# The step inputs of the next scan direction are made three states earlier, in one of two buffers that take turns

## The edit

`dtu` and `tmp` are replaced by two buffers `work[0]` and `work[1]`. Direction k has its step inputs in `work[k % 2]`; the other is scratch. `step_input` of the next direction is issued in states 12, 13 and 14, one tile in each, between scan 1 and scan 2 of that state and ahead of `outputs`; state 15 has none. The three ScalarE copies that start the sum of the next image (`start_sum`), which stood one each in states 12, 13 and 14 of an image's last direction, stand all three in state 15, between the decays of tiles 1 and 2.

```diff
-        dtu = sb("dtu", [P, CT, L])
+        work = [sb(f"work_{i}", [P, CT, L]) for i in range(2)]
...
-        tmp = sb("tmp", [P, CT, L])
...
-        ROW_N, DT_N, SUM_N, FOLD_N = 6, 8, 4, 2
+        ROW_N, DT_N, SUM_N, FOLD_N, INPUT_N = 6, 8, 4, 2, 12
...
+        def step_buf(k):
+
+            return work[k % 2]
+
+        def scratch(k):
+
+            return work[1 - k % 2]
+
+        def rest_of(k):
+
+            return step_buf(k)[:, CT - 1, :]
...
             def start_sum(b, j):
                 act.wait_ge(u_ready, b * CT + (j + 1))
-                act.activation(tmp[:, j, :], u[:, j, :], ACT.Copy, scale=dsum[:, j:j + 1]).then_inc(acc_init, 1)
+                act.wait_ge(*emptied(("b", b - 1, K - 1, N - 1, len(columns(b - 1)) - 1)))
+                act.activation(scratch(0)[:, j, :], u[:, j, :], ACT.Copy, scale=dsum[:, j:j + 1]).then_inc(acc_init, 1)
...
-                if k == K - 1 and n - (DT_N + CT + 1) in range(CT) and after:
-                    start_sum(b + 1, n - (DT_N + CT + 1))
+                if k == K - 1 and n == N - 1 and after:
+                    for j in range(CT):
+                        start_sum(b + 1, j)
...
             def step_input(b, k, j):
 
                 dve.wait_ge(dt_read, dt_use(b * K + k, j, NH - 1) + 1)
                 if k == 0 and b:
                     dve.wait_ge(u_ready, b * CT + (j + 1))
-                dve.tensor_tensor(dtu[:, j, :], dt[:, k % 2, j, :], u[:, j, :], ALU.mult).then_inc(dtu_done, 1)
+                if k == TURN:
+                    dve.wait_ge(u_turn, b * (2 * CT) + 2 * CT)
+                if k == GN_K + 1 and b + 1 < NB:
+                    dve.wait_ge(*emptied(("sums", b + 1, 1)))
+                if j == CT - 1:
+                    dve.wait_ge(split_step, (b * K + k + 1) * SPLIT_STEPS)
+                dve.tensor_tensor(step_buf(k)[:, j, :], dt[:, k % 2, j, :], u[:, j, :], ALU.mult).then_inc(dtu_done, 1)
...
                 scan(b, k, n, 0)
                 if more and k == K - 1 and n == 0:
                     shift(b + 1)
-                if after and last:
-                    step_input(*after, 0)
                 side(0)
                 if not last:
                     inputs(b, k, n + 1, 0)
                 scan(b, k, n, 1)
-                if after and last:
-                    step_input(*after, 1)
...
                 if first and not last:
                     inputs(b, k, n + 1, 1)
+                if after and n - INPUT_N in range(CT):
+                    step_input(*after, n - INPUT_N)
                 outputs(b, k, n)
                 scan(b, k, n, 2)
                 if not last:
                     inputs(b, k, n + 1, 2 if first else 1)
                 elif after:
-                    step_input(*after, 2)
                     for s in range(len(columns(after[0]))):
                         inputs(*after, 0, s)
```

More of the change, by code:

```diff
@@ L107, in build @@
         BLOCKS = [(j, o) for j in range(CT) for o in range(CT) if abs(j - o) <= 1]
-        gm_w = tmp[:, 0, 0:len(BLOCKS) * P].rearrange("p (g n) -> p g n", n=P)
-        rest = tmp[:, 2, :]
+        gm_w = work[1][:, 0, 0:len(BLOCKS) * P].rearrange("p (g n) -> p g n", n=P)
         vv = spare[:].rearrange("p t l -> p (t l)").rearrange("p (s c) -> p s c", c=C)
@@ L522, in total @@
                 if k == 0 and n == 0 and b:
-                    pool.tensor_tensor(tmp[:, j, :], tmp[:, j, :], h[:, j, :], ALU.add).then_inc(acc_done, count)
+                    pool.tensor_tensor(scratch(k)[:, j, :], scratch(k)[:, j, :], h[:, j, :], ALU.add).then_inc(acc_done, count)
                     return
@@ L527, in total @@
                 if k == TURN and n == 0:
-                    pool.tensor_tensor(tmp[:, j, :].rearrange("p (w h) -> p w h", h=HH), turned_rows(acc[:, j, :]),
+                    pool.tensor_tensor(scratch(k)[:, j, :].rearrange("p (w h) -> p w h", h=HH), turned_rows(acc[:, j, :]),
                                        h[:, j, :].rearrange("p (w h) -> p w h", h=HH), ALU.add).then_inc(acc_done, count)
                     return
-                so_far = tmp if n == 1 and (k == TURN or k == 0 and b) else acc
+                so_far = scratch(k) if n == 1 and (k == TURN or k == 0 and b) else acc
                 pool.tensor_tensor(acc[:, j, :], so_far[:, j, :], h[:, j, :], ALU.add).then_inc(acc_done, count)
@@ L632, in split_middle @@
                     act.wait_ge(*emptied(("rows", b, k, NH - 1)))
-                act.activation(bcs[MID:, k % 2, :], rest[MID:, :], ACT.Copy).then_inc(split_step, 1)
+                act.activation(bcs[MID:, k % 2, :], rest_of(k)[MID:, :], ACT.Copy).then_inc(split_step, 1)
             def split_last(b, k):
                 act.wait_ge(split_step, (b * K + k) * SPLIT_STEPS + 4)
-                act.activation(bcs[LOW:, k % 2, :], rest[LOW:, :], ACT.Copy).then_inc(split_step, 1)
+                act.activation(bcs[LOW:, k % 2, :], rest_of(k)[LOW:, :], ACT.Copy).then_inc(split_step, 1)
             def step_sizes(b, k, j, s, bank, count=1):
@@ L666, in turn_image @@
                 if i < CT:
-                    act.activation(tmp[:, j, :].rearrange("p (w h) -> p w h", h=HH), turned_rows(u[:, j, :]),
+                    act.activation(scratch(TURN - 1)[:, j, :].rearrange("p (w h) -> p w h", h=HH), turned_rows(u[:, j, :]),
                                    ACT.Copy).then_inc(u_turn, 1)
@@ L670, in turn_image @@
                     act.wait_ge(u_turn, t0 + (j + 1))
-                    act.activation(u[:, j, :], tmp[:, j, :], ACT.Copy).then_inc(u_turn, 1)
+                    act.activation(u[:, j, :], scratch(TURN - 1)[:, j, :], ACT.Copy).then_inc(u_turn, 1)
             def first_window(b, k, n):
@@ L815, in side @@
                         for s in range(NH):
-                            norm_squares(b, 0, tmp, s)
+                            norm_squares(b, 0, scratch(0), s)
                     if T_KV <= m < T_TILE:
@@ L974, in split_half @@
                 use = "rows", b, k, s
-                dve.tensor_tensor(rest[:, part], banks(bank_of(use)), bcs[:, k % 2, part], ALU.subtract
+                dve.tensor_tensor(rest_of(k)[:, part], banks(bank_of(use)), bcs[:, k % 2, part], ALU.subtract
                                   ).then_inc(emptied(use)[0], 1)
@@ L980, in split_first @@
                 dve.wait_ge(split_step, (b * K + k) * SPLIT_STEPS + 1)
-                dve.tensor_tensor(rest[:], xd[:], bcs[:, k % 2, :], ALU.subtract).then_inc(split_step, 1)
+                dve.tensor_tensor(rest_of(k), xd[:], bcs[:, k % 2, :], ALU.subtract).then_inc(split_step, 1)
             def split_rest(b, k):
                 dve.wait_ge(split_step, (b * K + k) * SPLIT_STEPS + 3)
-                dve.tensor_tensor(rest[LOW:, :], rest[LOW:, :], bcs[LOW:, k % 2, :], ALU.subtract).then_inc(split_step, 1)
+                dve.tensor_tensor(rest_of(k)[LOW:, :], rest_of(k)[LOW:, :], bcs[LOW:, k % 2, :], ALU.subtract).then_inc(split_step, 1)
             def step_input(b, k, j):
@@ L1001, in inputs @@
                 dve.wait_ge(*filled(("b", b, k, n, s)))
-                dve.tensor_tensor(dbu[:, n % 2, :, a:z], dtu[:, :, a:z], tiles(banks(RB)[:, 0:z - a], z - a), ALU.mult
+                dve.tensor_tensor(dbu[:, n % 2, :, a:z], step_buf(k)[:, :, a:z], tiles(banks(RB)[:, 0:z - a], z - a), ALU.mult
                                   ).then_inc(row_free, 1)
@@ L1474, in side @@
                     if m == T_NORM:
-                        norm_var(b * 3 + 1, tmp, 0)
+                        norm_var(b * 3 + 1, scratch(0), 0)
                     if 1 <= i + 1 < TT:
@@ L1500, in side @@
                     if m == T_NORM:
-                        norm_var(b * 3 + 1, tmp, 1)
+                        norm_var(b * 3 + 1, scratch(0), 1)
                     if m == T_TILE - 1:
```

## The program it belongs to

```python
# xs: the image in four orders (K = 4 directions), L = 1024 positions, D = 384 channels, N = 16 states
x_dbl = einsum('bkdl,kcd->bkcl', xs, x_proj_weight)        # dts, Bs, Cs
dt = softplus(einsum('bkrl,kdr->bkdl', dts, dt_projs_weight) + bias)
A = -exp(A_logs)
def step(h, inp):                                          # along L
    dtt, ut, bt, ct = inp
    h = h * exp(dtt[..., None] * A) + (dtt * ut)[..., None] * bt[:, :, None, :]
    y = einsum('bkdn,bkn->bkd', h, ct)
    return h, y
ys = scan(step) + Ds * u
y = gelu(layernorm(cross_merge(ys)))                       # sums the four directions
x = x + y
# then, for the tokens of each image
t = t + attention(layernorm(t))
t = t + experts(layernorm(t))                              # gate, top 2 of 4, two matmul layers each
```

## Where the time went without the edit

| what | before |
|---|---|
| median of three runs | 4279.63 us |
| profiled execution: its time / its span | 4277.73 us / 4275.9 us |
| VectorE busy | 3215.1 us (75%) |
| GpSimd busy | 3023.8 us (71%) |
| ScalarE busy | 2017.5 us (47%) |
| TensorE matmul busy | 3467.7 us (81%) |
| scan, one of 128x1024 (768 of them) | 2.287 us |
| step input, one tile (48 of them) | mean 1.595 us, median 1.308, least 1.191, most 2.683 |
| VectorE idle before scans | 198.2 us, of which 151.9 ended by ScalarE's decay |
| VectorE idle before `inputs` | 118.8 us, of which 107.6 ended by TensorE's broadcast row |
| last scan-layer work on VectorE | `inputs` start up to 3550.2 us |

### One profiled run, no edit

How to read it: one execution, slowest core, us unless ns; L and a number is a source line. 1 busy time by engine, 2 the same in 40 slices (tenths; PEclk the granted TensorE clock), 3 DMA queues, 4 the chain that set the end, 5 groups by cost and what they waited for, 6 DMA issues and landing times.

```text
span 4275.9 us, 26856 instructions
## 1 busy us (share of the span) xinstructions
PE 3467.7 (81%) x9129; PEld 1617.1 (38%) x9240; DVE 3215.1 (75%) x2030; ACT 2017.5 (47%) x2105; POOL 3023.8 (71%) x1422
## 2 busy tenths in 40 slices
PE   5666666477998999487998997688999895899999
PEld 2222222145334334154343342363333332644443
DVE  5999999989888888989888889898888894100000
ACT  2434344354665657455655565455656553211111
POOL 3888788789888889798888898798889893000000
PEclk8777778778999999688999998798999997999999
DMA  2111111111232223112232232112222231012222
GB/s 81 54 44 50 44 44 60 50 35 57 99 102 94 94 97 104 59 40 79 97 108 82 98 114 84 45 62 80 94 99 98 94 106 36 23 52 74 74 76 72
DMA packets 79409, 316.22 MB, mean 74 GB/s; under 512 B 9245, under 2 KB 16285, under 8 KB 79273
## 3 DMA queue, kind: packets, MB, share of 16 engines
q1 hardware_dynamic: 79272, 314.51, 21.8%
HBM read 306.55 MB, written 7.93 MB: 74 GB/s over the span
## 4 chain that ended last, share of the span: by engine, by line
PE 36%; DVE 29%; ACT 16%; issue 10%; POOL 8%; DMA 0%; SPq 0%; DVEq 0%; POOLq 0%; another core or an unknown queue 0%; ACTq 0%
DVE h L1017 17%; PE ps L1521 12%; PE ps L1539 11%; ACT ps L653 6%; DVE dbu L1002 6%; POOL h L512 5%; POOL acc L533 3%; ACT L653 3%; PE ps L1253 3%; ACT hid L792 2%; PE ps L1385 2%; ACT L792 2%; PE ps L1417 2%; PE ps L1438 1%; DVE ps L1154 1%
## 5 line engine op out<-in xcount | busy, mean ns | idle before, releaser
L1017 DVE TENSOR_TENSOR_SCAN h<-ps,dbu 128x1024 f32<-128x1024 f32 x768 | 1756.5, 2287 | 198.2 <-ACT ps L653 151.9
L512 POOL TENSOR_TENSOR h<-h,cbc 128x1024 f32<-128x1024 f32 (+1 forms) x768 | 1522.1, 1987 | 441.9 <-DVE h L1017 440.0
L653 ACT ACTIVATE ps<-dt,ch 128x1024 f32<-128x1024 f32 x768 | 858.7, 1118 | 1427.3 <-DVE h L1017 1425.3
L533 POOL TENSOR_TENSOR acc<-acc,h 128x1024 f32<-128x1024 f32 x602 | 1425.7, 2381 | 103.3 <-DVE h L1029 71.4
L1539 PE MATMUL ps<-hid,ring 128*128 128x512 f32 x2304 | 1090.6, 614 | 5.4 <-issue 2.1
L1521 PE MATMUL ps<-xln,ring 128*128 128x512 f32 x2304 | 1044.8, 597 | 27.3 <-ACT dt L643 17.7
L1002 DVE TENSOR_TENSOR dbu<-dtu,ps 128x1536 f32<-128x1536 f32 (+2 forms) x576 | 898.4, 1560 | 118.8 <-PE ps L1350 107.6
L1539 PEld LDWEIGHTS ps<-hid,ring 128*128 128x128 f32 x2304 | 450.8, 197 | 544.1 <-issue 520.2
L1521 PEld LDWEIGHTS ps<-xln,ring 128*128 128x128 f32 x2304 | 438.9, 192 | 549.5 <-issue 517.1
L792 ACT ACTIVATE hid<-ps,b_sb 128x512 f32<-128x512 f32 x384 | 254.5, 685 | 447.0 <-PE ps L1521 445.2
L1385 PE MATMUL ps<-h,ident 128*128 128x512 f32 x512 | 351.9, 828 | 102.2 <-POOL h L512 102.2
(11 more groups left out here) (135 smaller groups left out, 2132.3 us busy)
## 6 DMA issues: line engine op xcount, KB each, us to landing
ring<-in_wpk SPq DMA_DIRECT2D x192, 768.0 KB, 4.2
cbc<-c_rows SPq DMA_DIRECT2D x256, 512.0 KB, 3.7
spare<-in_x SPq DMA_DIRECT2D x7, 1536.0 KB, 8.3
out<-x SPq DMA_DIRECT2D x4, 1536.0 KB, 7.5
ring<-qk_rows SPq DMA_DIRECT2D x4, 576.0 KB, 5.9
ring<-in_wqkv SPq DMA_DIRECT2D x4, 576.0 KB, 6.9
tmp<-in_gmat SPq DMA_DIRECT2D x4, 448.0 KB, 3.4
u<-in_x SPq DMA_DIRECT2D x1, 1536.0 KB, 8.1
```

Of the source, the lines that this page charges most:

```text
L512: pool.tensor_tensor(h[:, j, first:], h[:, j, first:], cbc[:, n % 2, first:], ALU.mult).then_inc(hc_done, 1)
L533: pool.tensor_tensor(acc[:, j, :], so_far[:, j, :], h[:, j, :], ALU.add).then_inc(acc_done, count)
L653: act.activation(banks(DA, 2), dt[:, k % 2, j, :], ACT.Exp, scale=nega[:, j, n + k * N:n + k * N + 1]).then_inc(da_done, 1)
L1017: dve.tensor_tensor_scan(rev(h[:, j, :], k), rev(banks(DA, 2), k), rev(dbu[:, n % 2, j, :], k), 0.0, ALU.mult, ALU.add).then_inc(scan_done, 1)
```

## Measured

The kernel needs nearly the same time, 0.4% more.

The changed kernel took 4296.59 us, the median of six runs (4294.38 to 4298.81), against 4279.95 us before (six runs, 4279.49 to 4280.75): a ratio of 1.004 with a 95% interval of 1.003 to 1.0051. It is slower by 16.6 us, 0.4%.

A forecast was written before the change was run, and what follows sets the result against it. VectorE was taken as the bound: three scans a state, and between them its own multiplies or ScalarE's decay. 9.6 + 6 + 3, some 18 us, less a few for waits, gave +15 us: 4294 us, range 4270 to 4315.

The forecast's parts named there:

- Slower, by the place of the step inputs: Whole kernel: 45 moved multiplies land where inputs or outputs already cover the decay; +15 us, chance 0.55 of slower by over 0.2%.
- First image, 9.6 us for four handovers: Handovers out of the first image's directions: +2.4 us each, since tile 1 in state 15 also stood under a decay.
- less a few for waits: First image: existing waits swallow a few us of the summed 18 us, leaving +15 us.
- each adds its length: Between scans 1 and 2 in the new places: each of three step inputs adds about 1.2 us a handover.
- cost almost nothing: State 15, between scans 0 and 1: tile 0 stood under a 1.12 us decay, so removing it gives nothing.
- tile 2 cost 1.20 us there: State 15, after the last scan: tile 2's multiply cost 1.20 us, which comes back when it is moved.
- Later images, 6 us for eleven handovers: Later images: 1.2 us each would make 13 us; VectorE's waits swallow some of both sides, so half, 6 us.
- Three bunched copies, 3 us: Three image ends: start_sum copies standing together take 3.4 us, making decay 2 about 1 us late each, 3 us.
- The strongest way to the other side: Later images: waits swallow the moved multiplies, eleven handovers get 2.4 us back; about 4263 us; faster by over 0.2%: chance 0.2.

## Afterwards

### Why the prediction was right, and which of its terms were off

The main cause of the 16.6 us: in the first image each of the twelve step inputs (the multiplies dt*u for the next scan direction) was moved from state 15, the last of a direction, to a place in states 12 to 14 where the gap between scan 1 and scan 2 was already full, and where a GpSimd product that reads SBUF had just started. It took 2.5 us there instead of 1.2. The four handovers of that image, from one direction to the next, became 19.7 us longer. With the first image alone put back to its old order the kernel took 4273.2 us, and its first image 755.2 instead of 773.2 us. With the same instructions one place earlier in the same gap, in the first image alone, the kernel took 4282.28 us and that image 759.9 us: some 13 of the 19.5 us were the waiting for GpSimd and what followed from it, about 6 the filled gap itself.

Point by point:

- **Slower, by the place of the step inputs.** Forecast +15 us, measured +16.6. The direction was right, and so was the place as the reason: a multiply that had stood under a decay, or once a handover, was put behind work that already covered the decay. With all of them back in state 15 and the rest of the change kept, the time was 4280.02 us against 4278.84, no difference. But the filled gap, which is all that the prediction priced in the first image, is the smaller part of its loss, 6 of 19.5 us. With the waiting for GpSimd taken out of that image, the whole kernel was 3.4 us slower than before, not 15.
- **First image, 9.6 us for four handovers, less a few for waits.** Measured 19.7 us. The step that failed is "each adds its length", with 1.20 us as the length. In the new place it was 2.54 us in the mean, since the multiply has both inputs in SBUF and waited for GpSimd's product. The gap between scan 1 and scan 2 grew by 2.2 to 2.4 us in each of the twelve states, 27.7 together, where the sum had 14.4. The lengths of the step inputs in the kernel before, from 1.191 to 2.683 us, had shown that such a wait exists; the sum used the shortest. With the step inputs one place earlier the same gaps grew by 1.0 to 1.2 us, 13.1 together, which is what the sum had. The other two terms held in size: state 15 gave back 4.8 us net in the four handovers (the sum had 4.8), and idle time before `inputs` in states 12 to 14 swallowed 4.0 us ("a few").
- **Tile 0 "cost almost nothing" in state 15, tile 2 cost 1.20 us there.** Both were off in the first image, and they cancelled. Tile 0 took 2.0 to 2.6 us, for it waited for a running GpSimd sum, where the decay asks for a gap of 1.2; without it that gap got 0.7 to 1.2 us shorter, 3.8 in four handovers. Behind the last scan, where tile 2 had stood, only 1.7 us came back instead of 4.8, since the next instructions then waited longer for TensorE's rows. In the kernel before, VectorE with tile 0 and then tile 1, and the GpSimd sum beside tile 0:

```profile
229.69 2.55 DVE L993 TENSOR_TENSOR dtu<-dt,u 128x1024 f32<-128x1024 f32 x1
234.37 1.19 DVE L993 TENSOR_TENSOR dtu<-dt,u 128x1024 f32<-128x1024 f32 x1
228.83 2.34 POOL L533 TENSOR_TENSOR acc<-acc,h 128x1024 f32<-128x1024 f32 x1
```

- **Later images, 6 us for eleven handovers.** Measured 1.5 us for them, between -3.5 and +2.0 each. State 15 of the first handover of each image got 5.6 us shorter, since the three step inputs there had taken 2.66, 1.92 and 1.39 us beside GpSimd and pieces of attention. In states 12 to 14 the step inputs added 0.4 to 3.6 us a handover. For the later images as a whole the sign was wrong: with the change in them alone the kernel was 5.6 us faster than before.
- **Three bunched copies, 3 us.** Measured 0.54 to 0.67 us of lateness for scan 2 at an image end, some 2 us for three; below what the runs resolve.
- **What the sum left out.** States 1 to 11 of the later images took 7.9 us less, though nothing is changed in them, and what follows the last scan took 3.3 us more. Both go with TensorE's granted clock. Of the 7.9 us, 5.0 lie in one place: state 8 of the second direction of each later image took 16.84 us instead of 18.49. For image 2, a stretch shortly ahead of the slow part of that state and one in it, in the kernel before and then in the changed kernel (length, busy time of TensorE matmul, weight load, VectorE, ScalarE, GpSimd, then the clock, the share and the rate of DMA):

```profile
1157.00:1167.00 10.00, 9.15 (x24) 3.79 (x23) 9.27 (x8) 4.21 (x5) 9.92 (x5) 1.00 0.37 117
1169.00:1179.00 10.00, 9.95 (x20) 3.79 (x20) 8.34 (x5) 7.36 (x7) 6.01 (x3) 0.86 0.09 14
1176.00:1186.00 10.00, 9.16 (x23) 3.79 (x21) 9.27 (x8) 4.09 (x5) 9.92 (x5) 1.00 0.36 119
1188.00:1198.00 10.00, 10.00 (x25) 4.20 (x24) 9.74 (x6) 7.90 (x9) 7.42 (x4) 1.00 0.23 70
```

  Ahead of it TensorE was equally busy in both, 9.15 and 9.16 us of 10, at a clock of 1.00; in it the clock was 0.86 as a mean in the one and 1.00 in the other. With all step inputs back in state 15 the three states took 18.49 us again, so this gain comes from moving them in the later images. The other 3.0 us lie in the last direction, where the clock was 0.87 instead of 0.77 in state 4 and 0.85 instead of 0.72 in state 10. They are no gain: behind the last scan attention of the last image ran at 0.84 and 0.88 in two stretches of 137 and 100 us, against 0.85 and 0.90 before, and took the 3.3 us more. The last direction and what follows it together differ from those of the kernel before by 0.3 us or less in the changed kernel and in each of the four others, also with all step inputs back in state 15 (2.0 us less, then 2.0 more). Why the clock was granted so stays open.
- **The strongest way to the other side**, that the later images swallow the moved multiplies and gain 26 us. The sign was right for them and the size was not: with the first image put back, the kernel was 5.6 us faster than the one before, not 26.

So it is luck that the total came so close, for two misses cancelled: some 13 us too little in the first image (9.6 less a few, against 19.5), and about 15 us too much in the later ones (6 and 3 forecast, -5.9 measured), with 3.3 us at the end to make it up.

### What to carry to other kernels

- Price a VectorE instruction with two SBUF inputs by what GpSimd has running at the moment it will be issued, not by its shortest length. A spread from 1.2 to 2.7 us for one shape in the kernel before was the sign of it; issue it where it is ahead of GpSimd's instruction, released by the same event, if GpSimd has the slack.
- Before moving work "out of the way", look which gaps between scans are already full. A gap that is held open by another engine's decay takes a multiply for nothing; a second one in it costs its whole length. The best use of one change can differ by phase: here the same move lost 19.5 us in the image that VectorE bounds, and with the move in the other images alone the kernel was 5.6 us faster than before.
- With differences of some microseconds in a kernel of four milliseconds, compare the starts of a recurring instruction in both traces stretch by stretch, before the medians are explained.

### What the runs showed of the hardware

Which of the two engines waits is decided by well under a microsecond: a step input that started 0.95 us after the product took 2.48 us; one that started 0.16 us ahead of it (201.29 and 201.45, with the step inputs right behind scan 1 in all images) took 1.20 us while the product took 3.24. A GpSimd sum does the same as a product: in the kernel before, a step input that started 0.86 us behind one took 2.55 us. `inputs`, with one operand in PSUM, took 1.19 us beside a running product.

The granted clock of TensorE changed with a shift of work elsewhere: in state 8 of the second direction of image 2 the same work ran at a mean of 1.00, 0.86 or 0.50 over 10 us in three kernels (0.50 is 1.2 GHz of 2.4), and the state took 16.84, 18.49 and 21.84 us. With the step inputs right behind scan 1 in all images the 0.50 came in image 2 and image 4 and not in image 3. In the three stretches of image 2 TensorE had been busy 9.15 to 9.36 us of a stretch of 10 us shortly before, at a clock of 1.00; what makes the difference stays open.
